# Two attention heads per score step on halves of the array's rows, with q and k split in the projection and x transposed by the host

## What was changed

- `x` is handed in a second time, transposed by the host, as the input `x_t`; the 512 transposes of the projection and their identity go. The layout of the projection's work is two halves of 512 columns per batch, with x split directly from the loaded tile.
- The weights are loaded and split one after the other through one buffer.
- q and k leave the projection already split: ScalarE writes the high part with the bias, VectorE the low part; device memory holds q high, q low, k high and k low of a head pair side by side. The attention stage loads them with one transfer per pair and splits nothing.
- A step of the attention stage is 128 query rows of two heads. One head of the pair stands on rows 0 to 63, the other on rows 64 to 127. The scores of a step are twelve products (two halves of the keys, three terms, two heads in turn) of 64 rows each, in place of four of 128 rows per tile.
- A mixing unit is two steps of two heads, in four parts. In each step TensorE's order is now: turnings of head 0, a quarter, scores of three steps ahead, turnings of head 1, a quarter, output product if there is one.
- On VectorE and ScalarE the mask, the exponential and the copies are ordered by head in the same way; the division runs one step ahead of the turnings instead of two tiles. The mask is kept for one batch and rebuilt for the next during the last pair's steps. The eight output products of a batch lie in the twelve steps from its last two on.

The core of the diff:

```diff
 LN_EPS = 1e-5
+TERMS = ((0, 0), (0, 1), (1, 0))
+QH, QL, KH, KL = 0, 1, 2, 3
...
-        w_raw = sb("w_raw", [P, 3, KD, D], F32)
+        w_raw = sb("w_raw", [P, KD, D], F32)
...
+        x_raw = sb("x_raw", [P, KD, N], F32)
+        xt_hi = sb("xt_hi", [P, 2, KD, N], F32R)
...
+        def kind(n):
+
+            half, m = n // PER_HALF, n % PER_HALF
+            if m < QK_ITEMS:
+                return half, (m // PAIRS, m % PAIRS), None
+            return half, None, half * V_ITEMS + m - QK_ITEMS
...
+            def load_w(n, w):
+                if n:
+                    sp.wait_ge(w_lo_done, n)
+                sp.dma_start(w_raw[:, :, :], w.rearrange("(k p) n -> p k n", p=P)).then_inc(w_in, 16)
+
...
+                    half, qk, tile = kind(n)
+                    if n % PER_HALF == 0:
+                        until(pe, x_split, r, 2 * ROUND, 2 * par + half + 1)
+                    if r is 0 and par == 0 and half == 0 and n in (0, PAIRS, QK_ITEMS):
+                        pe.wait_ge(w_lo_done, 1 + n // PAIRS)
+                    until(pe, emptied, r, ROUND * ITEMS, par * ITEMS + n - BANKS + 1)
+                    out = bank[n % BANKS][:, :]
+                    if qk:
+                        which, pair = qk
+                        product(out, lambda i, j, k: (w[i][:, which, k, pair * P:(pair + 1) * P],
+                                                      x[j][:, par, k, half * HALF:(half + 1) * HALF]))
+                    else:
+                        product(out, lambda i, j, k: (x[i][:, par, k, tile * P:(tile + 1) * P], w[j][:, 2, k, :]))
+
...
+            def split_x(r, par, half):
+                until(act, x_in[half], r, 16 * ROUND, 16 * (par + 1))
+                until(act, filled, r, ROUND * ITEMS, (par - 2) * ITEMS + (half + 1) * PER_HALF)
+                cols = slice(half * HALF, (half + 1) * HALF)
+                nc.scalar.activation(xt_hi[:, par, :, cols], x_raw[:, :, cols], ACT.Copy).then_inc(x_hi_done, 1)
+
+            def high(r, par, n):
+                half, qk, tile = kind(n)
+                if not qk:
+                    return
+                which, pair = qk
+                m = qk_count(n)
+                until(act, qk_out[m % QK_RING], r, 16 * ROUND * 2 * QK_ITEMS // QK_RING,
+                      16 + 16 * ((par * 2 * QK_ITEMS + m) // QK_RING))
+                until(act, filled, r, ROUND * ITEMS, par * ITEMS + n + 1)
+                nc.scalar.activation(out_qk[:, m % QK_RING, 0, :], bank[n % BANKS][:, :], ACT.Identity,
+                                     bias=bias_qk[:, which, pair:pair + 1]).then_inc(high_done, 1)
...
+            def empty(r, par, n):
+                half, qk, tile = kind(n)
+                if qk:
+                    which, pair = qk
+                    m = qk_count(n)
+                    until(dve, high_done, r, ROUND * 2 * QK_ITEMS, par * 2 * QK_ITEMS + m + 1)
+                    nc.vector.scalar_tensor_tensor(out=out_qk[:, m % QK_RING, 1, :], in0=bank[n % BANKS][:, :],
+                                                   scalar=bias_qk[:, which, pair:pair + 1],
+                                                   in1=out_qk[:, m % QK_RING, 0, :].bitcast(F32),
+                                                   op0=ALU.add, op1=ALU.subtract).then_inc(emptied, 1)
...
-    ROUND = 2
...
-    MASKS = ROUND * QT
-    OUTS = ROUND * QT
+    FIRST, LAST = 0, BATCH - 1
+    STEPS = PAIRS * QT
+    TILES = 2 * STEPS
+    UNIT = 2
+    PARTS = 4
+    UNITS = STEPS // UNIT
+    PU = QT // UNIT
+    CH = UNIT * P
...
-    CH = UNIT // 2 * P
-    WO_SLOTS = (17, 25)
     RING = 4
-
...
     def out_slot(o):
-
-
-        return (o // QT + 1) * BT + 11 * (o % QT) // 8
+        return o // QT * STEPS + 30 + 11 * (o % QT) // 7
 
     def mask_slot(n):
-
-        return (n // QT - 1) * BT + 4 + 8 * (n % QT)
+        return 3 * QT - 1 + n
...
+            def load_qk(r, g):
+                until(sp, scored, r, STEPS, (g - 1) * QT)
                 sp.nop(nofuse=True)
-                b, rows = r * ROUND + h // HEADS, slice(h % HEADS * HD, (h % HEADS + 1) * HD)
-                where = slice(b, b + 1) if isinstance(b, int) else bass.ds(b, 1)
-                for dst, which, done in ((k_raw, 1, k_in), (q_raw, 0, q_in)):
-                    for n in range(2):
-                        sp.dma_start(dst[n * HD:(n + 1) * HD, :],
-                                     qk_all[where, which, rows, :].rearrange("o p n -> p (o n)")).then_inc(done, 16)
...
+            def normalise(r, t, head):
+                if head == 0:
+                    until(pool, inverted, r, STEPS, t + 1)
+                    pool.nop(nofuse=True)
+                part = prob[:, t % RING, head, :]
+                nc.gpsimd.tensor_scalar(part, part, row_inv[:, t % RING, head:head + 1], 1.0,
+                                        ALU.mult, ALU.mult).then_inc(normed, 1)
...
             def scores(r, t):
-                h, q = t // QT, t % QT
-                buf = h % 2
+                g, q = t // QT, t % QT
                 if q == 0:
-                    until(pe, k_split, r, ALL_HEADS, h + 1)
-                    until(pe, q_split, r, ALL_HEADS, h + 1)
-
-                until(pe, masked, r, TILES, t - 1)
-                for n, k in enumerate((k_hi, k_lo)):
-                    for half in range(2):
-                        cols = slice(half * HALF, (half + 1) * HALF)
-                        last = nc.tensor.matmul(score[t % 2][:, cols], q_stack[:, buf, q * P:(q + 1) * P],
-                                                k[:, buf, cols], start=n == 0, stop=n == 1)
...
+                    until(pe, qk_in[g % 2], r, PAIRS // 2 * 16, (g // 2 + 1) * 16)
+                until(pe, masked, r, TILES, 2 * t)
+                for half in range(2):
+                    cols = slice(half * HALF, (half + 1) * HALF)
+                    for n, (a, b) in enumerate(TERMS):
+                        for head in range(2):
+                            rows = slice(head * HD, (head + 1) * HD)
+                            last = nc.tensor.matmul(score[head][:, cols],
+                                                    qk[rows, g % 2, QH + a, q * P:(q + 1) * P],
+                                                    qk[rows, g % 2, KH + b, cols],
+                                                    start=n == 0, stop=n == len(TERMS) - 1)
                 last.then_inc(scored, 1)
 
-            def turn(r, t):
...
+            def turn(r, t, head):
+                m = 2 * t + head
...
             def mix(r, u, part):
-
-
-                h = u * UNIT // QT
-                pair = h // 2
+                g = u // PU
                 if part == 0:
-                    if u % 4 == 0:
-                        until(pe, v_in[pair % 2], r, ALL_PAIRS // 2 * 16, (pair // 2 + 1) * 16)
+                    if u % PU == 0:
+                        until(pe, v_in[g % 2], r, PAIRS // 2 * 16, (g // 2 + 1) * 16)
                     for half in range(2):
-                        until(pe, kept[half], r, TILES, (u + 1) * UNIT)
-
+                        until(pe, kept[half], r, TILES, (u + 1) * 2 * UNIT)
                     until(pe, att_done, r, UNITS, u)
                 for k in range(QT // PARTS * part, QT // PARTS * (part + 1)):
-                    for n in range(2):
-                        chunk = n if h % 2 == 0 else 1 - n
-                        last = nc.tensor.matmul(mixed[n * HD:(n + 1) * HD, 0:CH],
-                                                v_pair[:, pair % 2, k, h % 2 * HD:(h % 2 + 1) * HD],
-                                                prob_t[:, u % 2, k, chunk, :], start=k == 0, stop=k == QT - 1)
+                    for head in range(2):
+                        rows = slice(head * HD, (head + 1) * HD)
+                        last = nc.tensor.matmul(mixed[rows, 0:CH], v_pair[:, g % 2, k, rows],
+                                                prob_t[:, u % 2, k, head, :], start=k == 0, stop=k == QT - 1)
                 if part == PARTS - 1:
                     last.then_inc(mixed_done, 1)
...
             def slot(r, t):
-                u, step = t // UNIT - 1, UNIT // PARTS
-                if there(r, t + AHEAD, TILES):
-                    scores(r, t + AHEAD)
-                if t % step == step - 1 and there(r, u, UNITS):
-                    mix(r, u, t % UNIT // step)
-                if t >= 0 and there(r, t, TILES):
-                    turn(r, t)
+                u = t // UNIT - 1
+                for head in range(2):
+                    if t >= 0 and there(r, t, STEPS):
+                        turn(r, t, head)
+                    if there(r, u, UNITS):
+                        mix(r, u, t % UNIT * 2 + head)
+                    if head == 0 and there(r, t + AHEAD, STEPS):
+                        scores(r, t + AHEAD)
                 for o in outs_of(r, t):
                     project_out(r, o)
 
             rounds(pe, slot)
...
+        def turned_out(half, t, head):
```

(140 more changed lines are left out.)

495 lines of the change are left out of this document (189 added, 306 removed).

## The program it belongs to

```python
def layer(inputs, adj, Wq, bq, Wk, bk, Wv, bv, Wo, bo):
    q = (inputs @ Wq + bq).reshape(bs, n, N_HEADS, HEAD_DIM)
    k = (inputs @ Wk + bk).reshape(bs, n, N_HEADS, HEAD_DIM)
    v = (inputs @ Wv + bv).reshape(bs, n, N_HEADS, HEAD_DIM)
    logits = jnp.einsum('bqhd,bkhd->bhqk', q, k) / np.sqrt(HEAD_DIM)
    logits = jnp.where((adj > 0)[:, None, :, :], logits, NEG_INF)
    attn = jax.nn.softmax(logits, axis=-1)
    out = jnp.einsum('bhqk,bkhd->bqhd', attn, v).reshape(bs, n, EMBED_DIM)
    return jax.nn.relu(out @ Wo + bo)

x = _layernorm(x + layer(x, adj, Wq, bq, Wk, bk, Wv, bv, Wo, bo), axis=-1)
```

## Baseline

| what | value |
|---|---|
| time, median of 3 runs | 4526.6 us (4525.93 to 4526.73) |
| span of the profiled execution | 4522.7 us |
| TensorE busy | 4423.0 us, 98% |
| TensorE weight loads | 3331.3 us, 74% |
| VectorE busy | 3059.4 us, 68% |
| ScalarE busy | 2322.1 us, 51% |
| GpSimd busy | 2060.2 us, 46% |
| granted TensorE clock, in tenths | 9 in all 40 slices |
| DMA moved | 447.02 MB, mean 99 GB/s |

### Its profile

One profiled execution on the slowest core, in us unless ns is written; L12 is line 12 of the kernel. 1 busy time (PEld: TensorE's weight loads), 2 busy tenths in 40 slices (PEclk: granted clock), 3 DMA queues, 4 the chain that ended last, 5 costly groups with the idle time before them and its releaser, 6 DMA issues.

```text
span 4522.7 us, 82394 instructions
## 1 busy us (share of the span) xinstructions
PE 4423.0 (98%) x27136; PEld 3331.3 (74%) x27136; DVE 3059.4 (68%) x5774; ACT 2322.1 (51%) x3974; POOL 2060.2 (46%) x1927
## 2 busy tenths in 40 slices
PE   9999999999899999999999999999999999999998
PEld 7888888888577777777777777777777777777776
DVE  3233232332688787878877787888788877888886
ACT  1000000000575766767575767666675757575764
POOL 0000000000466666656665665666566656666654
PEclk9999999999999999999999999999999999999999
DMA  4233232332533233333333333333333333333231
GB/s 161 109 123 125 109 123 111 121 119 99 153 83 103 73 100 95 90 100 85 103 85 92 84 98 81 103 85 103 86 91 97 80 104 85 103 80 103 71 84 53
DMA packets 213081, 447.02 MB, mean 99 GB/s; under 512 B 20928, under 2 KB 86464, under 8 KB 212672
## 3 DMA queue, kind: packets, MB, share of 16 engines
q1 hardware_dynamic: 204752, 410.60, 30.9%
q0 software_dynamic: 7920, 31.46, 2.0%
HBM read 307.76 MB, written 134.22 MB: 98 GB/s over the span
## 4 chain that ended last, share of the span: by engine, by line
PE 52%; ACT 9%; DVE 7%; issue 5%; DMA 0%; ACTq 0%; POOL 0%; DVEq 0%; SPq 0%; POOLq 0%
PE mixed L604 16%; PE turned L585 15%; PE score L574 14%; PE outp L621 7%; ACT prob L670 4%; DVE prob_t L754 2%; ACT q_stack L660 2%; DVE q_stack L720 2%; ACT att_hi L688 2%; DVE z L775 1%; ACT prob_t L679 1%; DVE z L772 1%; DVE stats L779 1%; DVE prob L739 0%; DVE row_inv L746 0%
## 5 line engine op out<-in xcount | busy, mean ns | idle before, releaser
L519 POOL TENSOR_SCALAR prob<-prob,row_inv 128x1024 f32<-128x1024 f32 x1024 | 1241.5, 1215 | 973.8 <-DVE row_inv L746 963.5
L670 ACT ACTIVATE prob<-prob,neg_max 128x1024 f32<-128x1024 f32 x1024 | 1174.6, 1147 | 326.5 <-DVE neg_max L739 320.2
L739 DVE CUSTOM_DVE_ANT_0 prob<-score,mask 128x1024 f32<-128x1024 f32 x1024 | 1249.0, 1220 | 66.7 <-PE score L574 38.9
L585 PEld LDWEIGHTS turned<-ident,prob 128*128 128x128 f32 x8192 | 913.0, 141 | 354.2 <-issue 120.4
L585 PE MATMUL turned<-ident,prob 128*128 128x128 f32 x8192 | 1122.1, 277 | 50.8 <-DVE prob_t L754 38.2
L604 PE MATMUL mixed<-prob_t,v_pair 128*64 128x256 f32 x8192 | 997.0, 385 | 0.1
L679 ACT ACTIVATE prob_t<-turned 128x512 f32<-128x512 f32 x1024 | 611.9, 598 | 732.8 <-PE turned L585 711.2
L754 DVE COPY prob_t<-turned 128x512 f32<-128x512 f32 x1024 | 696.4, 680 | 394.2 <-PE turned L585 389.5
L604 PEld LDWEIGHTS mixed<-prob_t,v_pair 128*64 128x64 f32 x8192 | 542.4, 136 | 409.1 <-issue 186.7
L574 PE MATMUL score<-k_hi,q_stack 128*128 128x512 f32 x2048 | 714.9, 430 | 22.3 <-DVE q_stack L720 12.6
L574 PE MATMUL score<-k_lo,q_stack 128*128 128x512 f32 x2048 | 643.2, 395 | 0.0
(11 more groups left out here) (58 smaller groups left out, 4145.7 us busy)
## 6 DMA issues: line engine op xcount, KB each, us to landing
qk_all<-out_qk SPq DMA_DIRECT2D x128, 512.0 KB, 2.6
k_raw<-qk_all SPq DMA_DIRECT2D x256, 256.0 KB, 3.9
q_raw<-qk_all SPq DMA_DIRECT2D x256, 256.0 KB, 5.0
adj_in<-in_adj_dram SPq DMA_DIRECT2D x128, 512.0 KB, 5.7
v_all<-out_v SPq DMA_DIRECT2D x128, 256.0 KB, 2.0
v_pair<-v_all SPq DMA_DIRECT2D x64, 512.0 KB, 6.1
x_res<-in_x_dram SPq DMA_DIRECT2D x128, 256.0 KB, 2.8
out_dram<-z SPq DMA_DIRECT2D x128, 256.0 KB, 3.6
```

Source lines behind the costliest of these rows:

```text
L519: nc.gpsimd.tensor_scalar(prob[:, t % RING, :], prob[:, t % RING, :], row_inv[:, t % RING:t % RING + 1], 1.0, ALU.mult, ALU.mult).then_inc ...
L585: last = nc.tensor.transpose(turned[half][:, n * P:(n + 1) * P], prob[:, t % RING, k * P:(k + 1) * P], ident[:, :])
L670: nc.scalar.activation(prob[:, t % RING, :], prob[:, t % RING, :], ACT.Exp, bias=neg_max[:, t % RING:t % RING + 1], scale=-1.0, accum_out= ...
L739: nc.vector.tensor_tensor_reduce(out=prob[:, t % RING, :], in0=score[t % 2][:, :], in1=mask[:, j % 2, q, :], scale=-SCALE, scalar=3e38, op ...
```

## Timing with the edit

The kernel now needs 5.6% more time.

The changed kernel takes 4779.17 us, the kernel before 4526.32 in the same comparison: ratio 1.0558, 95% interval 1.0543 to 1.0573. It is slower by 253 us; the forecast was 4150 us.

What follows compares the result with a forecast made beforehand. TensorE was taken to bound both stages. From 4526 us, minus 51 (transposes) and 404 (scores), plus 15 (weights at the start) and 65 (new waits), gives 4151; forecast 4150 us, range 3980 to 4340.

Steps and rivals of the forecast that it cites:

- Some 65 us of new waits, a guess: Attention stage: a mixing unit starts one turning after the last, mixed-bank copy and subtraction queue behind an exponential; adds 65 us.
- Row halves overlap: Attention scores: products on different row halves run at once, as on column halves, giving six slots for twelve products.
- The way to slower that the prediction named: Attention scores: row halves do not overlap, 2.82 us a step, 317 us more, near 4870 us; slower given 0.09.
- Six slots of 0.235, 1.41 us; that saves 0.79 us: Attention scores: a step takes 1.41 us instead of 2.2, saving 0.79 us in each of 512 steps, 404 us.
- Turnings and mixing keep their number: Attention stage: turnings and mixing products stay the same in number; the sum gives them no change in time.
- Projection: Projection stage: removing 512 transposes saves 51 us; loading the weights one after another costs 15 us at the start.

## Looking back

### Why the prediction was wrong

The forecast was 4150 us, 8% faster; the changed kernel took 4779.2, slower by 253 us than the 4526.3 of before. The main cause is a new wait that was seen and mis-sized: each mixing unit (two steps, where a step is 128 query rows of two heads) waits for VectorE to empty the one bank that holds the mixed result, 308.8 us in 255 waits by the trace. With the mixing begun a quarter of a unit later, so that scores and turnings stand between two units, and the two copies out of the bank moved to match, the wait fell to 1.9 us and the kernel took 4467.5 us: 311.7 us less, the whole slowdown and more. With two quarters joined behind the second turnings, which changes TensorE's order alone, it fell to 2.9 us as well.

- **"Some 65 us of new waits, a guess": the step that failed and turned the sign; it measured 308.8 us.** The prediction named the place (a unit starts one turning after the last one ended) and put it down to a queue behind ScalarE's exponential. It is VectorE's queue. In 228 of 256 units ScalarE's copy starts within 0.3 us of the end of the mixing; the subtraction on VectorE is what comes late, in two ways.
  - In 179 of the 255 waits it stands behind a mask of 1.22 us. From the end of the mixing to the end of the subtraction 1.52 us pass (median), and only 1.02 us of turnings cover them. These waits are 0.55 us each, 100 us together. Mask and subtraction stood in the page before with 1220 and 422 ns, and the diff has the order of VectorE's work; the two were not put together.
  - In the other 76 it stands behind the layer norm of an output product, three passes of 0.69 us and a short one, which in turn waits for the output product that TensorE runs after the mixing. 6.05 us pass (median), and the output product and the turnings cover 3.9 of them. These waits are 2.1 to 5.4 us each, 209 us together: two thirds of the wait. The prediction does not mention the layer norm. No run moved it alone in the changed kernel; in the kernel with joined quarters, where it held up the copies of turnings instead, moving it alone took 145.6 us off.
- **"Row halves overlap" (two products on different halves of the array's rows run at once): right.** With all twelve products on one half the scores of a step went from 1.59 to 2.95 us, so alternating halves run two at a time. The way to slower that the prediction named, 4870 us for halves that do not overlap, came near the measured time and is not what happened. The grounds given, mixing products on column halves 122 ns apart against 512-column products 235 ns apart, did not decide it: a mixing product has 256 columns, half as many, and is in plain float32, not in the fast format. The single records of the trace before do show that column halves overlap: the mixing products start in pairs 7 ns apart, a pair every 0.22 us.
- **"Six slots of 0.235, 1.41 us; that saves 0.79 us" (the scores of a step, twelve products in pairs): too much.** Scores take 1.59 us, 0.18 more than six slots, and those of two tiles before took 2.11 and not 2.2. The saving is 0.52 us a step.
- **"Turnings and mixing keep their number": their number, not their time.** Eight turnings ahead of full-row scores took 0.85 us; ahead of mixing or of row halves they take 1.02. Sixteen mixing products in one group took 1.88 us, in two groups 2.02. A step after has five changes between the full array, column halves and row halves, two tiles before had two. This gives back 0.48 us a step, nearly all that the scores saved. The kernel before with its mixing cut into quarters, begun one tile later, and nothing else changed rose to 4748.0 us (ratio 1.0488), some 128 us of that by such prices, and a new wait of 82.4 us came with it. The Trainium skill, page "TensorEngine Tiling (Array Packing)", section "Key Properties", states that a change of tiling mode drains TensorE. The trace fits that: a group ahead of a change takes 0.09 to 0.17 us longer here; the drain itself no record shows.
- **Projection: right in kind, 18.6 us too small.** 51 us saved less 15 at the start was forecast, 36 net; the first score starts 54.6 us earlier. Where the rest comes from was not tested. TensorE now starts at 18.27 us, waiting for the first weights, 12 us later than before.

Put right one by one (scores, turnings and mixing, in us a step), the sum comes near the kernel with the mixing begun later, in which the wait is gone: 4151 - 65 + 512 x (0.27 + 0.34 + 0.14) = 4470 us, against 4467.5 measured. That it is this close is in part luck: it leaves out the 18.6 us more that the projection gained, and a wait of 40.3 us that this kernel has elsewhere. What stays open is the clock's share: the mean granted clock fell from 0.997 to 0.983, and 1.4% of the span is at most 67 us, an estimate; it came back with the waits gone (0.991, and 0.997 in the best kernel), so it was not measured apart from them.

The gain that the change can give appears once the order is mended. With the quarters joined the kernel took 4479.6 us and waited 99.6 us for copies of turnings; with the layer norm of an output product one step later as well, so that it does not stand ahead of such a copy, it took 4334.0 us, ratio 0.9576 (0.956 to 0.9592). In that order, eight full products in place of the twelve halves took 4441.0 us, so the row halves themselves are worth some 107 us at most.

### What to carry to other kernels

Where a bank has one buffer, add up the whole path that empties it in the order of each engine's queue, with every instruction that stands ahead of it there and what that one waits for, in the rare steps (here those with an output product) as well as in the common one, and compare that with the work that lies between two uses; moving the start of a unit by one group can be worth more than the arithmetic saved. Price a group of products by the distance to the next group, with the neighbours that it will have, and count the changes between full array, row halves and column halves before cutting work into smaller pieces.

### What the runs showed of the hardware that was not expected

- Products of 64 rows on different halves overlap fully: twelve in 1.59 us, a pair every 0.23 us, where on one half they take 2.95 us, one every 0.23 us.
- TensorE takes such products out of the program's order. With three in a row on each half they still started in pairs (1.60 us a step), where the program's order would need nine turns of 0.23 us; with six in a row they took 2.16 us. The Trainium skill, page "TensorE: Matmul & The Clock Gate", section "Part 3: Packing small matmuls", has matmuls start and end strictly in program order, without reordering. The six pairs of this run do not fit that, and the measurement decides.
- A change between full array and halves costs 0.09 to 0.17 us in the group ahead of it, for row and column halves alike, and some 0.06 us in turnings that follow one. Eight turnings took 0.79 us between an output product and full-row scores (no change), 0.85 with a change before them alone, 0.97 with one after them alone, and 1.02 with both.
- The granted clock falls where TensorE idles in the kernel after. Two stretches of its windows (length, TensorE busy and count, weight loads, VectorE, ScalarE, GpSimd, granted clock, DMA share, GB/s):

```profile
2200.00:2220.00 20.00, 18.90 (x140) 12.60 (x139) 12.42 (x25) 10.93 (x21) 12.85 (x12) 1.00 0.52 185
2220.00:2240.00 20.00, 14.65 (x90) 9.62 (x88) 9.35 (x18) 5.56 (x10) 7.96 (x12) 0.83 0.11 30
```

In the second TensorE idles 5.35 us of 20 and its clock averages 0.83, so a part of the stretch ran at 1.2 GHz in place of 2.4; in the first it idles 1.1 us and the clock stays full. Idle time is not all: with all twelve score products on one half, TensorE waited for the mixed bank as long as in the changed kernel (307.6 us), and the mean clock fell to 0.926 from 0.983.
